# Cross-attention scores of a head as one 96-row contraction over query halves stacked by DMA

### Which function is being tuned?

```python
# layer 0
q = (layernorm(x) @ Wq0).reshape(B, T, 16, 32)
k = (layernorm(ctx) @ Wk0).reshape(B, 77, 16, 32)
v = (layernorm(ctx) @ Wv0).reshape(B, 77, 16, 32)
w = softmax(einsum('bthd,bnhd->btnh', q, k) / sqrt(32), axis=n)
x1 = x + einsum('btnh,bnhd->bthd', w, v)
# layer 1
Q, K, V = x1 @ Wq.T + bq, ctx @ Wk.T + bk, ctx @ Wv.T + bv     # 16 heads each
c = softmax(Q K^T / sqrt(32)) V
out = layernorm(c @ Wo.T + bo + x1)
```

### What does the change do?

The high and low halves of the queries are first written to a common buffer, and then 12 DMA transfers for each pair of query groups of a block stack high, low and high again into 96 rows per head. The keys of a head are stacked as high, high and low, so one matmul of 96 rows and 77 columns gives the scores of a head, eight for a unit. The key stack lies in DRAM and the current keys and values are fetched by DMA instead of ScalarE copies. Layer 0's values get the output bias added in advance; the query bias of layer 1 is corrected for it, and GpSimd's separate addition goes. The input, the normalised rows, the first layer's result and the context have buffers of their own, the input and the first layer's result two each by the parity of the block. The steady rounds are unrolled in pairs, and the plan of items is laid out anew.

```diff
-    plan = {(0, 0): ("cT2", "wo1"), (0, 1): ("xT3", "wo2"), (0, 2): ("cT3", "qb0"), (0, 3): (None, "wo3"),
-            (0, 4): (None, "qb1"), (0, 5): (None, "qb2"), (0, 6): (None, "qb3"), (0, 7): ("zT0", "zT1"),
-            (1, 0): ("zT2", "zT3"), (1, 1): (None, "qa0"), (1, 2): (None, "qa1"), (1, 3): ("cT0", "qa2"),
-            (1, 4): (None, "wo0"), (1, 5): ("cT1", "qa3"), (1, 6): ("xT0", "xT1"), (1, 7): ("xT2", None)}
+    plan = {0: (None, "qb0"), 1: ("cT3", "qb1"), 2: (None, "qb2"), 3: (None, "qb3"), 4: ("zT0", "wo2"),
+            5: ("zT1", "zT2"), 6: ("zT3", "wo3"), 7: ("xT0", "xT1"), 8: (None, "qa0"), 9: ("xT2", "qa1"),
+            10: (None, "qa2"), 11: ("cT0", "qa3"), 12: (None, "xT3"), 13: ("cT1", "wo0"), 14: (None, "wo1"),
+            15: ("cT2", None)}
...
+            def stack_keys(l):
+                ...
+                for j in range(GH):
+                    for seg, i in enumerate(KSEGS):
+                        src = k_all[l][HD * j:HD * (j + 1), i].rearrange("p b g c -> p b (g c)")
+                        sp.dma_start(k_stack[l][HD * seg:HD * (seg + 1), :, GK * j:GK * (j + 1)], src) \
+                            .then_inc(s_kst[l], 16)
+
+            def stack_queries(l, b, pair):
+                ...
+                for part in (HI, LO):
+                    if part == HI:
+                        sp.wait_ge(s_high, SPLIT.done(kind, 2 * pair + 1, b))
+                    else:
+                        sp.wait_ge(s_low, MISC.done(kind, 2 * pair + 1, b))
+                    for seg in range(len(SEGS)):
+                        if SEGS[seg] != part:
+                            continue
+                        for j in range(GH):
+                            h = 8 * pair + 2 * j
+                            sp.dma_start(q_stack[l][HD * seg:HD * (seg + 1), h:h + 2, :],
+                                         q_st[part][HD * j:HD * (j + 1), 2 * pair:2 * pair + 2, :]) \
+                                .then_inc(s_stack[l][pair], 16)
+
+            def renew_keys(l, b):
+                ...
+                sp.dma_start(k_now[l][0:SK, :], src).then_inc(s_kn[l], 16)
+
+            def renew_values(l, b):
+                ...
+                sp.dma_start(v_now[l][:], src).then_inc(s_vn[l], 16)
...
             def round_(m):
+                renew_values(1, m - 1)
+                stack_queries(1, m - 1, 0)
+                renew_keys(1, m - 1)
+                if not is_int(m, -1):
+                    load(m + 2, 0)
                 store(m - 2, 0)
+                stack_queries(1, m - 1, 1)
                 store(m - 2, 1)
+                if not is_int(m, -1):
+                    load(m + 2, 1)
+                    load(m + 2, 2)
+                    renew_values(0, m + 1)
+                    load(m + 2, 3)
+                stack_queries(0, m + 1, 0)
+                if not is_int(m, -1):
+                    renew_keys(0, m + 1)
                 store(m - 2, 2)
+                stack_queries(0, m + 1, 1)
                 store(m - 2, 3)
...
@@ GpSimd
-            def bias_x1(b, t):
-                ...
-                pool.tensor_tensor(x1b[:, t, :], x1[:, t, :], rows_bc[:, 0, :], ALU.add).then_inc(s_x1b, 1)
...
@@ TensorE
             def make_scores(layer, b, u, in_bank):
...
                 for g in range(2):
-                    for r, (i, j) in enumerate(((HI, HI), (HI, LO), (LO, HI))):
-                        mm = pe.matmul(scores[:, half, g, 0:GK], q[i][:, 2 * half + g, t * P:(t + 1) * P],
-                                       k_now[layer][:, j, 2 * half + g, :], start=(r == 0), stop=(r == 2))
+                    for j in range(GH):
+                        mm = pe.matmul(scores[:, half, g, j * C:(j + 1) * C],
+                                       q_stack[layer][0:SK, 8 * half + 2 * j + g, t * P:(t + 1) * P],
+                                       k_now[layer][0:SK, j * GK + (2 * half + g) * C:j * GK + (2 * half + g + 1) * C],
+                                       start=True, stop=True)
                 mm.then_inc(s_scores, 1)
...
-            with pe.Fori(2, STEADY) as m:
-                round_(m)
+            with pe.Fori(1, STEADY // 2) as k:
+                round_(At(k, 0))
+                round_(At(k, 1))
...
@@ ScalarE
-            def renew_kv(layer, b, part):
-                ...
-                if part < GH:
-                    r = slice(part * HD, (part + 1) * HD)
-                    act.activation(k_now[layer][r, :, :, part * C:(part + 1) * C], src[r], ACT.Copy)\
-                       .then_inc(s_kv[layer], 1)
-                else:
-                    act.activation(v_now[layer][:], src, ACT.Copy).then_inc(s_kv[layer], 1)
...
@@ VectorE
-                    dve.scalar_tensor_tensor(zc[:, t, :], bank_of(kind, t, b), 1.0 / UPW, x1b[:, t, :], ALU.mult,
-                                             ALU.add).then_inc(s_low, 1)
+                    dve.scalar_tensor_tensor(cf[:, t, :], bank_of(kind, t, b), 1.0 / UPW, x1[parity(b)][:, t, :],
+                                             ALU.mult, ALU.add).then_inc(s_low, 1)
```

More of the change, by code:

```diff
@@ L31, with __init__, __add__, __sub__ @@
 HI, LO = 0, 1
-X0, X1 = 0, 1
+class At:
+    def __init__(self, k, c):
+        self.k, self.c = k, c
+    def __add__(self, n):
+        return At(self.k, self.c + n)
+    def __sub__(self, n):
+        return At(self.k, self.c - n)
+    def __mul__(self, n):
+        return self.k * (2 * n) + self.c * n
+    def __floordiv__(self, n):
+        return (self.k * 2 + self.c) // n
+def parity(b):
+    return (b if isinstance(b, int) else b.c) % 2
+def of_parity(b, n):
+    return (b // 2 + 1) * n if isinstance(b, int) else b.k * n + (b.c // 2 + 1) * n
 class Order:
@@ L141, in items_of_round @@
     def items_of_round(m):
-        found = [item_at(m, layer, u, place) for layer in range(2) for u in range(UNITS) for place in range(2)]
+        found = [item_at(m, s, place) for s in range(STEPS) for place in range(2)]
         return [i[:2] for i in found if i]
@@ L147, in build, with step_before, a_item_before @@
     SPLIT = Order(lambda m: [i for i in items_of_round(m) if i[0] != "wo"], where, FIRST)
-    def step_before(m, layer, u):
-        return (m, layer, u - 1) if u else (m, 0, UNITS - 1) if layer else (m - 1, 1, UNITS - 1)
-    def a_item_before(m, layer, u):
+    def step_before(m, s):
+        return (m, s - 1) if s else (m - 1, STEPS - 1)
+    def a_item_before(m, s):
         for _ in range(3):
[L156 to L159, removed]
+            m, s = step_before(m, s)
+            if item_at(m, s, 0) or not isinstance(m, int):
+                return item_at(m, s, 0)
+            m, s = step_before(m, s)
         return None
@@ L165, in in_turned, with last_in_bank @@
         return isinstance(b, int) and (kind, t, b) in [
[L166 to L172, removed]
+            ("qa", 1, 0), ("qa", 3, 0), ("qb", 1, BLOCKS - 1), ("qb", 3, BLOCKS - 1)]
+    def last_in_bank(m, s):
+        turned_bank = in_turned(*item_at(m, s, 1))
         while not isinstance(m, int) or m >= FIRST:
[L174 to L177, removed]
+            m, s = step_before(m, s)
+            if turned_bank and unit_at(m, s):
+                return None, unit_at(m, s)
+            item = item_at(m, s, 1)
             if item and in_turned(*item) == turned_bank:
@@ L184, in unit, with unit_at @@
         if layer == 0:
[L185 to L193, removed]
-        else:
-            at = (1, m - 1, u - UNITS) if layer == 0 else (0, m + 1, u - UNITS)
-        return at if exists(at[1]) else None
+            return u + 1 if isinstance(b, int) and b == 0 else b * STEPS + (u + 1 - UNITS)
+        return b * STEPS + (u + 1 + (UNITS if isinstance(b, int) and b == BLOCKS - 1 else STEPS))
+    def unit_at(m, s):
+        if s < 0:
+            m, s = m - 1, s + STEPS
+        elif s >= STEPS:
+            m, s = m + 1, s - STEPS
+        layer, u = divmod(s, UNITS)
+        return (layer, m - layer, u) if exists(m - layer) else None
     ctx = ExitStack()
@@ L263, in build @@
         s_low = sem("low_taken")
+        s_stack = [[sem(f"q_stacked{l}{pair}") for pair in range(2)] for l in range(2)]
+        s_kn = [sem(f"keys_now{l}") for l in range(2)]
+        s_vn = [sem(f"values_now{l}") for l in range(2)]
         s_scores = sem("scores_made")
@@ L356, in build @@
                 places.append((h, s + h - a, lo - h * C, hi - h * C, lo - P * j))
+        STACKED = 16 * GH * len(SEGS)
         def bank_of(kind, t, b):
             steps = plan_of(b + where[kind, t]).items()
-            u = next((u for (_, u), (at_a, _) in steps if at_a == f"{kind}{t}"), None)
-            if u is not None:
-                return scores[:, (u + 1) % 2, 0, :]
+            s = next((s for s, (at_a, _) in steps if at_a == f"{kind}{t}"), None)
+            if s is not None:
+                return scores[:, (s + 1) % 2, 0, :]
             return turned[:, 1, :] if in_turned(kind, t, b) else misc[:]
@@ L373, in raw, with load @@
```

(204 more changed lines are left out.)

470 lines of the change are left out of this document (165 added, 305 removed).

### What does the profiler show before the change?

One profiled execution on the slowest core, in us unless ns is written; L12 is line 12 of the kernel. 1 busy time (PEld: TensorE's weight loads), 2 busy tenths in 40 slices (PEclk: granted clock), 3 DMA queues, 4 the chain that ended last, 5 costly groups with the idle time before them and its releaser, 6 DMA issues.

```text
span 1249.2 us, 29726 instructions
## 1 busy us (share of the span) xinstructions
PE 1146.1 (92%) x9968; PEld 779.2 (62%) x9968; DVE 1080.9 (87%) x2372; ACT 787.8 (63%) x1407; POOL 477.5 (38%) x783
## 2 busy tenths in 40 slices
PE   5857899999999999999999999999999999999795
PEld 3534566666666666666666666666666666666553
DVE  5757899989989999998989989998989989888866
ACT  3345666767666676767666676767666676766542
POOL 5302313526252433525252443525352343515242
PEclk9979999999999999999999999999999999999997
DMA  6353010202011020202011020202011020100001
GB/s 218 60 101 128 27 60 14 90 9 76 25 42 50 25 76 8 92 8 76 17 50 50 19 81 8 92 8 74 18 46 55 17 84 9 61 10 27 10 18 43
DMA packets 53620, 61.88 MB, mean 50 GB/s; under 512 B 24085, under 2 KB 24597, under 8 KB 53577
## 3 DMA queue, kind: packets, MB, share of 16 engines
q1 hardware_dynamic: 53577, 61.31, 15.7%
HBM read 26.44 MB, written 16.78 MB: 35 GB/s over the span
## 4 chain that ended last, share of the span: by engine, by line
PE 65%; DVE 17%; issue 7%; ACT 3%; SPq 2%; DMA 2%; DVEq 0%; POOL 0%; POOLq 0%; ACTq 0%
PE misc L597 24%; PE misc L705 13%; PE scores L725 11%; PE turned L735 7%; PE heads_out L753 7%; DVE xT L1092 4%; DVE probT L1127 3%; PE scores L691 3%; DVE top L1112 3%; DVE prob L1120 3%; SPq L394 2%; DVE x L1149 1%; DMA xin<-xnew 1%; DVE rden L1135 1%; ACT probT L907 1%
## 5 line engine op out<-in xcount | busy, mean ns | idle before, releaser
L597 PE MATMUL misc<-xT,w_q 128*128 128x512 f16 x1476 | 345.4, 379 | 11.4 <-DVE xT L1092 9.9
L725 PE MATMUL scores<-k_now,q_all 128*128 128x308 f16 x1536 | 246.9, 297 | 26.8 <-DVE xT L1092 17.4
L907 ACT ACTIVATE probT<-turned 128x384 f16<-128x384 f32 (+1 forms) x512 | 194.2, 433 | 110.2 <-PE turned L735 109.6
L597 PEld LDWEIGHTS misc<-xT,w_q 128*128 128x128 f16 x1476 | 142.8, 98 | 159.5 <-DVE xT L1092 14.7
L1127 DVE TENSOR_TENSOR probT<-turned,probT 128x384 f16<-128x384 f32 (+1 forms) x512 | 235.8, 461 | 3.4 <-ACT probT L907 3.4
L902 ACT ACTIVATE prob<-prob 128x616 f32<-128x616 f32 x256 | 184.7, 722 | 52.5 <-DVE prob L1120 52.0
L1120 DVE TENSOR_TENSOR prob<-scores,top 128x616 f32<-128x616 f32 x256 | 203.5, 795 | 12.4
L735 PE MATMUL turned<-ident,prob 128*128 128x128 f32 x1280 | 184.5, 275 | 25.3 <-DVE probT L1127 22.4
L1112 DVE TENSOR_REDUCE top<-scores 128x8 f32<-128x616 f32 x256 | 199.8, 780 | 2.0 <-PE scores L725 1.7
L735 PEld LDWEIGHTS turned<-ident,prob 128*128 128x128 f32 x1280 | 151.5, 141 | 71.6 <-ACT prob L902 17.3
L753 PE MATMUL heads_out<-v_now,probT 128*128 128x66 f16 (+1 forms) x3840 | 183.6, 199 | 4.2 <-DVE zc L1149 2.7
(11 more groups left out here) (118 smaller groups left out, 1329.2 us busy)
## 6 DMA issues: line engine op xcount, KB each, us to landing
xnew<-x SPq DMA_DIRECT2D x64, 256.0 KB, 2.7
xin<-xnew SPq DMA_DIRECT2D x64, 256.0 KB, 2.7
result<-zc SPq DMA_DIRECT2D x64, 256.0 KB, 2.0
x1b<-w_turned SPq DMA_DIRECT2D x2, 1024.0 KB, 9.2
x<-w_turned SPq DMA_DIRECT2D x1, 1024.0 KB, 6.8
x<-wk SPq DMA_DIRECT2D x1, 1024.0 KB, 8.6
x1b<-wv SPq DMA_DIRECT2D x1, 1024.0 KB, 5.1
x<-wq SPq DMA_DIRECT2D x1, 1024.0 KB, 5.3
```

The lines of the kernel that those rows point to most:

```text
L597: mm = pe.matmul(dst, w[a][:, k, g * P:(g + 1) * P], act[b][:, k, :], start=(n == 0), stop=(n == 3 * KC - 1))
L725: mm = pe.matmul(scores[:, half, g, 0:GK], q[i][:, 2 * half + g, t * P:(t + 1) * P], k_now[layer][:, j, 2 * half + g, :], start=(r == 0), ...
L907: act.activation(probT[HI][u % 2][:, a:z], turned[:, part, 0:z - a], ACT.Copy).then_inc(s_phigh, 1)
```

### What were the times without the change?

| | |
|---|---|
| time, median of 3 (lowest to highest) | 1251.25 us (1250.33 to 1252.81) |
| the profiled execution, its own time | 1251.44 us, span 1249.2 us |
| TensorE matmul busy | 1146.1 us, 92% |
| TensorE weight load busy | 779.2 us, 62% |
| VectorE busy | 1080.9 us, 87% |
| ScalarE busy | 787.8 us, 63% |
| GpSimd busy | 477.5 us, 38% |
| transfers | 61.88 MB in 53620 packets, 15.7% of 16 DMA engines |
| chain that ended last | TensorE 65%, VectorE 17%, issue 7%, ScalarE 3% |

### Did it help?

Change in run time: +1.4%.

| | before | after |
|---|---|---|
| time, median | 1250.79 us (4 runs, 1250.1 to 1252.81) | 1269.12 us (4 runs, 1266.19 to 1269.72) |
| ratio to before, 95% interval | | 1.0145 [1.0128, 1.0162] |
| span of the profiled execution | 1249.2 us | 1267.1 us |
| TensorE matmul busy | 1146.1 us, 92% | 1069.4 us, 84% |
| VectorE busy | 1080.9 us, 87% | 1086.2 us, 86% |

The kernel became 1.45% slower, against a forecast of 5% faster. Every engine's share of the span fell or stayed, so the lost time is waiting. The busy times by stretch answer to the earlier trace rows; the columns are the same.

What follows compares the result with a forecast made beforehand. TensorE was taken to bound the kernel, with VectorE becoming the limit after the change. 1251 us, less 65 for shorter steps, plus 8 for transfers, rounded down for a quicker ScalarE, gave 1190 us, between 1158 and 1228.

Steps and rivals of the forecast that it cites:

- cheaper score matmuls: Eight score matmuls of 77 columns replace six of 308; shorter steps over 256 units save 72 us, perhaps 65.
- three transfers before the first scores: Keys out, keys back and queries stacked, in a row before the first scores: about 2.7 us each, some 8 us more.
- the 4 of rounding: The total, 1251 - 65 + 8, was rounded down a little to 1190 us for a quicker ScalarE.
- the sum: Whole-kernel time: 1251 us, less 65 for shorter steps, plus 8 for transfers, rounded down to 1190 us.
- The slower case that the prediction named: Stacking transfers on one queue hold TensorE up 2 us at each of 64 stackings: about 1315 us; slower overall had 0.09.
- The saving on TensorE: Scores fall from 0.79 to about 0.30 us a unit: 0.49 us less in 256 units, 125 us if TensorE stayed limit.
- 0.28 us off the length of each step: A step of one unit falls from 4.48 to about 4.20 us, 72 us over 256 units.
- VectorE alone would be the limit: Per step, VectorE's untouched work of 4.06 us exceeds TensorE's, which falls to about 3.85, so VectorE becomes the limit.
- the 96 to 97%: Busy share assumed for VectorE as the new limit, as TensorE has now, giving a step of about 4.20 us.
- the replies to it: Key and value copies leaving ScalarE and bias addition leaving GpSimd only shorten the reply VectorE waits for; no separate size.
- the copies taken from ScalarE and GpSimd: Key and value copies (keys 91.8 us on ScalarE) and GpSimd's bias addition were called off the path.

### Why was the prediction wrong?

It forecast 1190 us: 65 us less from cheaper score matmuls in steps that VectorE would then limit, 8 us more for three transfers before the first scores. The time was 1269.12 us against 1250.79, ratio 1.0145. The 79 us between forecast and measurement are, counted from the starts of the units: 35 us of saving in the steady rounds that did not come (33.6 us instead of the 65 and the 4 of rounding), 25 us at the loop's back edges, 15 us at the start (23.2 instead of 8), and 3 us at the end.

**The main cause of the slowdown is the loop over pairs of rounds.** Its body is twice as long and no longer stays loaded: the loop over single rounds moved no instructions between 300 and 640 us, the loop over pairs 0.61 MB. At each of the five jumps back to the body's start TensorE and VectorE stop and ScalarE waits for TensorE, which then restarts at a lower granted clock (0.66 over 10 us). A half-round, the eight units of one layer, takes 38.0 to 39.5 us there instead of 33.7, 25.2 us more in all. With the steady rounds written out and nothing else altered, the changed kernel took 1241.76 us, ratio 0.9941 to the kernel before. With the loop over pairs put into the kernel before and nothing else altered, that took 1267.59 us, ratio 1.0141. The prediction did not price the unrolling at all.

**The first scores wait for the stacking, and the sum had 8 us for it where the start lost 23.2.** The prediction took three landings of 2.7 us each. The landings were about right in size (3.9 us for the keys out, 2.9 for the keys back, 2.0 for a stacking), but the cost is the issue: SyncE needs 0.59 us for each of the 24 transfers of a block and layer, 15.7 us in a row, and those of block 1 also stood behind a fetch of values that waits for the block before. Issuing those of block 1 early gave 10 us back (1258.76 us). That the rest of the 23.2 us is stacking too is not shown: 7.3 us of it lie before the first maximum search, where TensorE waits 4.2 us for the first half of block 0's stackings and the keys take 24 issues of their own, 7.6 in the units of block 0, where TensorE waits 7.5 us for the second half of the stackings, and 9.6 in the eight units behind the step to block 1. That step itself was as long in the kernel before (22.7 us, 21.4 with the change). In the steady rounds the stacking is hidden, as the sum had it: there is no wait for it in the middle of the trace. The slower case that the prediction named, 2 us of waiting at each of 64 stackings, did not occur; it looked for bandwidth where issue time was the price, and for all blocks where only the first two and the last are exposed. At the end, 24 stackings, a fetch of keys and a store stand in a row on the queue before the last scores; sharing the stackings between two queues brought those scores forward by 3.2 us in the trace (1265.93 us, within the noise).

**The saving on TensorE was sized rightly, its worth was not.** Busy time of the score matmuls fell by 128 us (246.9 to 118.8), as forecast (125). But the sum took 0.28 us off the length of each step, from 4.48 to 4.20, on the premise that VectorE alone would be the limit. The 4.48 us was one heavy step of the chain and not the mean, which is 70.5/16 = 4.41 us, and after the change a mean step takes 68.4/16 = 4.27. The gain is 0.13 us a step. This is the step of the sum that failed most: it left out the handover of the bank. Two limits appear together, and no run separates them. In the chain, two projections in a row start 4.33 us apart, since one bank goes from TensorE (2.78 us) to ScalarE (0.70) to VectorE (0.76) and back; a second bank was not tried. And VectorE does not reach the 96 to 97% that the forecast gave it, it stops at 94% (65.56 of 70 us). The kernel before with two thirds of its score matmuls left out, and no transfers added, took 1207.82 us, ratio 0.9671, with the same handover in its chain: a round went from 70.5 to 67.8 us, 0.17 us a step. That is what this relief is worth in such a plan, and the 2.7 us a round fit the floor that the handover sets.

**What was right:** VectorE and the replies to it take over from TensorE (the chain's shares went from 65 and 17% to 40 and 32%), and nothing shows a gain from the copies taken from ScalarE and GpSimd: the run with fewer score matmuls kept them and had rounds of 67.8 us, the changed kernel with its rounds written out has 68.2. No run took them away alone. The changed kernel with the rounds written out, block 1's stackings early and the last ones shared took 1229.41 us, ratio 0.9836: the idea gains 1.6% once its side costs are gone.

What stays open: how much of the remaining loss at the start is block 0's own stacking, how much the keys' and how much the new plan; that was not run. How long a body may be before it no longer stays loaded was not tried between one round and two. Nor was a steady loop over one round tried in the changed kernel, whose buffers alternate by parity.

### What carries over to other kernels?

When a change doubles a loop's body, look at the instruction queues' bytes and at the first step after the back edge: a body that no longer stays loaded cost 3.6 to 5.8 us per turn here, and straight code showed no gap. Price many small transfers by their issue time on one queue, and look for the places where nothing hides it, at the first and last block. Before crediting an engine's relief, follow one shared bank through all the engines that empty it, and take the mean step, not the step that the chain happens to show.

### What did the runs show of the hardware?

- A jump back to a body of two rounds stopped TensorE for 4.18 us in the changed kernel and 3.09 us in the kernel before looping over pairs, in one of five turns each (the chains show stops of 4.1 to 4.5 us in the one and 2.8 to 2.9 in the other, also at other turns); straight code with 1.80 MB of instruction traffic showed no such gap, and a body of one round with 0.57 MB none either. Between 300 and 640 us that body of one round moved no instructions at all, the changed kernel's body of two rounds 0.61 MB.
- The granted clock was 0.66 over the 10 us that hold the stop of 4.18 us and what follows it, and five turnings took 1.32 us instead of 0.55. In the kernel before looping over pairs the clock was 0.66 in the 10 us that begin 0.9 us after the stop, too. The back edge costs more than its own stop: the half-round with the stop of 3.09 us was 5.7 us longer than the others.
- One issue of a 64 KB transfer between partitions took SyncE 0.59 us and ScalarE 0.61 to 0.62 us, while a 256 KB load took 0.33 us to issue. The Trainium skill, DMA: Bandwidth & Descriptors, section "Anatomy of one DMA", gives about 50 ns for the sequencer and calls descriptor generation small, on GpSimd's path; on the queues used here the measured 0.59 us decides. The same page, "Rules for kernel authors", says that spreading transfers over engines only saves issue time; the run that shared the last stackings agrees, with 3.2 us at the one place where issue was waited for.
- 120157 packets instead of 53620, at 34% instead of 15.7% of the transfer engines, did not lengthen VectorE's work: its maximum search took 780 ns and its subtraction 794 ns in the changed kernel, 780 and 795 before.
